# A depthwise 9x9 convolution after local attention: values kept in SBUF, bands cut into two 32-row blocks, four 32-column tiles in turn

**Trace summary.** How to read it: one execution, slowest core, us unless ns; L and a number is a source line. 1 busy time by engine, 2 the same in 40 slices (tenths; PEclk the granted TensorE clock), 3 DMA queues, 4 the chain that set the end, 5 groups by cost and what they waited for, 6 DMA issues and landing times. The chain is left out here.

```text
span 3655.2 us, 86177 instructions
## 1 busy us (share of the span) xinstructions
PE 3428.5 (94%) x30810; PEld 2187.6 (60%) x31168; DVE 2272.2 (62%) x2919; ACT 1771.5 (48%) x3078; POOL 2130.6 (58%) x2383
## 2 busy tenths in 40 slices
PE   6999999999998899999999997899995697999999
PEld 4566666666665466666666665566665696444444
DVE  6787878878775888788887884677660014222221
ACT  6555555555556555555555554455542230333332
POOL 5899999999997699999999997232230000000000
PEclk9999999999999999999999998999997799999999
DMA  2000000000001000000000001311219993010110
GB/s 69 2 13 6 11 6 6 11 6 11 6 8 39 10 7 11 6 6 11 6 11 6 6 13 49 86 52 54 65 44 194 205 194 136 23 35 23 35 34 17
DMA packets 251318, 140.08 MB, mean 38 GB/s; under 512 B 206016, under 2 KB 225088, under 8 KB 250176
## 3 DMA queue, kind: packets, MB, share of 16 engines
q1 hardware_dynamic: 244448, 112.66, 13.1%
q10 hardware_dynamic: 6752, 25.91, 2.9%
HBM read 104.97 MB, written 33.55 MB: 38 GB/s over the span
## 5 line engine op out<-in xcount | busy, mean ns | idle before, releaser
L430 POOL TENSOR_TENSOR p_low<-probs 128x384 bf16<-128x384 f32 x2048 | 1865.0, 933 | 199.6 <-ACT probs L340 116.5
L340 ACT ACTIVATE probs<-sT 128x512 f32<-128x512 f32 x2048 | 1112.0, 595 | 900.8 <-PE sT L197 900.0
L487 DVE TENSOR_REDUCE chunk_max<-s_max 128x1 f32<-128x1024 f32 x960 | 1174.2, 1223 | 376.3 <-PE s_max L187 370.2
L210 PE MATMUL acc<-g_sb,probs 128*128 128x129 bf16 x8192 | 861.8, 221 | 5.0 <-POOL p_low L430 4.4
L212 PE MATMUL acc<-g_sb,p_low 128*128 128x65 bf16 x8192 | 832.5, 193 | 0.0
L210 PEld LDWEIGHTS acc<-g_sb,probs 128*128 128x128 bf16 x8192 | 739.0, 98 | 132.0 <-POOL p_low L430 13.3
L212 PEld LDWEIGHTS acc<-g_sb,p_low 128*128 128x128 bf16 x8192 | 728.7, 98 | 120.2 <-issue 0.3
L197 PE MATMUL sT<-q,kl 128*128 (+1 forms) x2048 | 777.6, 380 | 19.1 <-issue 0.4
L196 PE MATMUL sT<-q,kh 128*128 (+1 forms) x1698 | 645.9, 380 | 0.2 <-ACT q L346 0.2
L187 PE MATMUL s_max<-kh,q 128*128 128x512 bf16 x1920 | 574.7, 381 | 6.7 <-DVE chunk_max L487 6.5
L493 DVE TENSOR_TENSOR p_low<-probs 128x256 bf16<-128x256 f32 x1024 | 527.5, 515 | 61.9 <-ACT probs L340 61.7
(11 more groups left out here) (107 smaller groups left out, 3007.1 us busy)
## 6 DMA issues: line engine op xcount, KB each, us to landing
band<-in_taps SPq DMA_DIRECT2D x128, 320.0 KB, 6.0
conv_v_sb<-v_scratch ACTq DMA_DIRECT2D x16, 1024.0 KB, 18.0
x_ring<-in_x SPq DMA_DIRECT2D x16, 512.0 KB, 3.7
x_res<-in_x SPq DMA_DIRECT2D x32, 256.0 KB, 2.8
x_scratch<-y SPq DMA_DIRECT2D x32, 256.0 KB, 2.2
window_x_in<-x_scratch SPq DMA_DIRECT2D x16, 512.0 KB, 3.8
v_scratch<-window_vt SPq DMA_DIRECT2D x512, 16.0 KB
o_scratch<-window_o_sb ACTq DMA_DIRECT2D x16, 512.0 KB, 3.0
```

Of the source, the lines that this page charges most:

```text
L210: nc.tensor.matmul(out, p_high[:, u % 4, cols], g_sb[:, 2 * u + k, :], start=u == 0 and k == 0 and t % 2 == 0, stop=False, skip_group_chec ...
L340: nc.scalar.activation(probs[:, u % 4, k * GROUP:(k + 1) * GROUP], sT[:, SCORE_BANK[j]], ACT.Exp).then_inc(exped, 1)
L430: last = nc.gpsimd.tensor_tensor(p_low[:, u % 4, cols], probs[:, u % 4, cols], p_high[:, u % 4, cols], ALU.subtract)
L487: nc.vector.tensor_reduce(chunk_max[:, p:p + 1], s_max[:].rearrange("p h n -> p (h n)"), X, ALU.max).then_inc(pair_free, 1)
```

**Starting point.**

| what | value |
|---|---|
| time, median of 3 runs | 3656.95 us (3648.59 to 3663.03) |
| the profiled execution: time and span | 3657.04 us, 3655.2 us |
| mean granted TensorE clock | 0.971 |
| TensorE busy, share of the span | 3428.5 us, 94% |
| convolution's matmul records (L1220) | 2560, first at 2775.0 us, last at 3017.9 us |
| band loads (L602) | 128 transfers of 320 KB |
| first copy of `gz` (L1230), length of one | 2783.12 us, 0.69 us |
| copies to `v_ch` (L1200) | 64 of 1.20 us, 2 a group |
| attention's 64x32 matmul records (L835), median of one | 0.216 us |
| loads of `osum` (L1251), 4 of 2048 KB, issue to landing | 8.1 to 23.1 us |
| value loads (L1187) | 16 transfers of 1024 KB |
| value stores (L726) | 512 transfers of 16 KB |
| DMA packets under 512 B | 206016 of 251318 |

**Computes.**

```python
qkv = (xw @ qkv_w.T + qkv_b).reshape(-1, N, 3, NH, hd).transpose(2, 0, 3, 1, 4)
q, k, v = (qkv[0] * SCALE, qkv[1], qkv[2])
...
out = jnp.einsum('whnm,whmd->whnd', attn, v).transpose(0, 2, 1, 3).reshape(-1, N, C)
v6 = v.reshape(B, nw, nw, NH, WS, WS, hd)
img = v6.transpose(0, 4, 1, 5, 2, 3, 6).reshape(B, H, W, C)
pad = GK // 2          # GK = 9, C = 256, H = W = 64, B = 2
img = jax.lax.conv_general_dilated(img, gaze_w, (1, 1), ((pad, pad), (pad, pad)),
          dimension_numbers=('NHWC', 'HWIO', 'NHWC'), feature_group_count=C) + gaze_b
gz = img.reshape(B, WS, nw, WS, nw, C).transpose(0, 2, 4, 1, 3, 5).reshape(B * nw * nw, N, C)
out = (out + gz) @ proj_w.T + proj_b
```

**Modification.** The values never leave SBUF. `window_part` writes each chunk's values by SBUF to SBUF transfers, 8 a chunk, into `v_sb`, which holds each image row once, batch b on partitions 64b to 64b+63, all 64 columns and 256 channels. In `conv_part` four copies per group, each of 64 partitions and 512 values, spread this out into `v_ch` (both batches, both column shifts): ScalarE does the two of batch 0, VectorE the two of batch 1. `v_ch` is zeroed once for its padding; the loads from HBM are gone. The banded matrix is cut into two blocks of 32 output rows. Only 36 of the 64 input rows have taps for a block, so each transfer brings 36 rows, each one run of 6,400 bytes, and the rest of the ring of bands is zeroed once, before the first band load. A group now has 80 float32 matmuls of 128 rows by 32 columns instead of 40 of 128 by 64, in an order that takes four column tiles in turn (channel half, block) where before five matmuls in a row went to one of two tiles. The channel order of v in the weights is the natural one.

```diff
--- before.py
+++ after.py
@@ -36,10 +36,13 @@
 PADW = W + GK - 1
-QC = P // 4
 GE = (GK + 1) // 2
 BANDS = 4
-LINE = 128
+BLK = H // 2
+BROWS = BLK + GK // 2
+PITCH = BLK + GK - 1
+LINES = KT * 4 * GE
+RUN = LINES * PITCH
 EPS = 1e-5
@@ -595,15 +598,17 @@
 def load_band(engine, taps, band, band_landed, n, s):
-    for kt in range(KT):
-        for half in range(2):
-            line = taps[bass.ds(kt * P + n * 4, 1), half, 0:1]
-            src = bass.AP(tensor=line.tensor, offset=line.offset, ap=[[1, H], [2 * LINE, 4 * GE], [1, H]])
-            engine.dma_start(band[64 * half:64 * half + 64, s, kt].rearrange("p c e h -> p (c e) h"),
-                             src).then_inc(band_landed[s], 16)
-def window_part(nc, x1, qkvw, bv, rpb, vec, ident, v_img, o_att, taps, band, band_landed):
+    for half in range(2):
+        for blk in range(2):
+            run = taps[bass.ds(n, 1), half, blk * (GK // 2):blk * (GK // 2) + 1]
+            rows = 64 * half + (H - BROWS if blk == 0 else 0)
+            engine.dma_start(band[rows:rows + BROWS, s, blk],
+                             bass.AP(tensor=run.tensor, offset=run.offset, ap=[[1, BROWS], [1, RUN]])).then_inc(
+                                 band_landed[s], 16)
+def window_part(nc, x1, qkvw, bv, rpb, vec, ident, v_sb, o_att, taps, band, band_landed):
     with ExitStack() as ctx:
...
@@ -695,7 +701,7 @@
         def v_col(h):
-            return (2 * (h % 4) + h // 4) * HD
+            return h * HD
         def qm_head(rows, kt, r):
@@ -716,35 +722,27 @@
                     :, :, bass.ts(i, CHUNK)]).then_inc(x_landed[k], 16)
-            def store(b, i, k):
-                sp.wait_ge(vt_ready, (b * CHUNKS + i) * 2 + 4)
-                rows = v_img[b].rearrange("q (r i) (s c) n -> i c r s q n", i=WS, c=WS)[bass.ds(i, 1)]
+            def store(n):
+                b, i = divmod(n, CHUNKS)
+                sp.wait_ge(vt_ready, n * 2 + 4)
                 for c in range(W // WS):
-                    half = slice(64 * (c % 2), 64 * (c % 2) + 64)
-                    for q in range(4):
-                        sp.dma_start(rows[0, c, :, :, q], vt[half, k, c // 2, 64 * q:64 * q + 64]).then_inc(
-                            v_stored[k], 16)
-            def pair(b, i, following):
-                for k in range(2):
-                    if following:
-                        sp.wait_ge(centered, b * CHUNKS + 2 * i + k + 2)
-                        load(following[0], 2 * following[1] + k, k)
-                    store(b, 2 * i + k, k)
+                    sp.dma_start(v_sb[64 * b + i:64 * b + 64:WS, c::WS], vt[64 * (c % 2):64 * (c % 2) + 64, n % 2, c // 2]
+                                 ).then_inc(v_stored[n % 2], 16)
             load(0, 0, 0)
             load(0, 1, 1)
+            sp.wait_ge(band_zeroed, 1)
             for s in range(BANDS):
                 load_band(sp, taps, band, band_landed, s, s)
-            for b in range(B):
-                with sp.Fori(0, CHUNKS // 2 - 1) as i:
-                    pair(b, i, (b, i + 1))
-                pair(b, CHUNKS // 2 - 1, (b + 1, 0) if b + 1 < B else None)
+            for n in range(TILES):
+                if n + 2 < TILES:
+                    sp.wait_ge(centered, n + 2)
+                    load((n + 2) // CHUNKS, (n + 2) % CHUNKS, n % 2)
+                store(n)
             for k in range(2):
-                sp.wait_ge(v_stored[k], 16 * 32 * (TILES // 2) + 1)
+                sp.wait_ge(v_stored[k], 16 * (W // WS) * (TILES // 2) + 1)
                 sp.wait_ge(o_stored[k], 16 * (TILES // 2) + 1)
@@ -754,6 +752,7 @@
                 pool.sem_inc(s, free)
+            nc.gpsimd.memset(band[:], 0.0).then_inc(band_zeroed, 1)
             with pool.Fori(0, TILES) as n:
...
@@ -1127,31 +1126,35 @@
             denominators(TILES - 1, 3)
-def conv_part(nc, v_img, taps, band, band_landed, gz):
+def conv_part(nc, v_sb, taps, band, band_landed, gz):
     with ExitStack() as ctx:
-        def sb(name, shape, dt=F32):
-            return ctx.enter_context(nc.sbuf_tensor("conv_" + name, shape, dt))
         def sem(name):
             return ctx.enter_context(nc.semaphore("conv_" + name))
-        v_sb = sb("v_sb", [P, 2, B, PADW, 2 * QC])
-        v_ch = sb("v_ch", [P, 2, KT, 4, B, PADW])
+        v_ch = ctx.enter_context(nc.sbuf_tensor("conv_v_ch", [P, 2, KT, 4, B, PADW], F32))
         conv = [ctx.enter_context(nc.psum_tensor(f"conv{k}", [P, 4, B * W], F32)) for k in range(2)]
         padding_done = sem("padding_done")
-        v_landed = [sem("v_landed0"), sem("v_landed1")]
-        v_split = sem("v_split")
+        split_first = sem("split_first")
+        split_second = sem("split_second")
         convolving = sem("convolving")
...
         gz_copied = sem("gz_copied")
-        PERQ = QC // 4
-        GROUPS8 = 4 * PERQ
+        GROUPS8 = P // 4
+        def channels(b, n):
+            return v_sb[64 * b:64 * b + 64].rearrange("p w (k c) -> p k c w", k=KT)[:, :, bass.ds(4 * n, 4)]
+        def apart(half, s, b):
+            at = GK // 2 - half
+            return v_ch[64 * half:64 * half + 64, s, :, :, b, at:at + W]
         block = ctx.enter_context(nc.Block())
@@ -1169,40 +1172,17 @@
                 pool.sem_inc(s, n)
...
+            nc.gpsimd.memset(v_ch[:], 0.0).then_inc(padding_done, 1)
         @block.scalar
         def _(act):
...
+            act.wait_ge(padding_done, 1)
+            with act.Fori(0, GROUPS8 // 2) as j:
+                for s in range(2):
+                    act.wait_ge(convolved, 2 * j + s + BANDS - 1)
                     for half in range(2):
-                        at = GK // 2 - half
-                        act.dma_start(v_sb[64 * half:64 * half + 64, q % 2, b, at:at + W],
-                                      v_img[b, q]).then_inc(v_landed[q % 2], 16)
-            act.wait_ge(padding_done, 2 * B)
-            load(0)
-            act.wait_ge(padding_done, 4 * B)
-            load(1)
-            for q in range(4):
-                act.wait_ge(v_landed[q % 2], 64 * (q // 2 + 1))
-                with act.Fori(0, PERQ // 2) as j:
-                    for s in range(2):
-                        act.wait_ge(convolved, q * PERQ + 2 * j + s + BANDS - 1)
-                        for kt in range(KT):
-                            src = v_sb[:, q % 2, :, :, kt * QC:(kt + 1) * QC].rearrange("p b w c -> p c (b w)")
-                            last = nc.scalar.activation(v_ch[:, s, kt].rearrange("p c b w -> p c (b w)"),
-                                                        src[:, bass.ds(8 * j + 4 * s, 4)], ACT.Identity)
-                        last.then_inc(v_split, 1)
-                if q + 2 < 4:
-                    act.wait_ge(v_split, (q + 1) * PERQ)
-                    load(q + 2)
+                        last = nc.scalar.activation(apart(half, s, 0), channels(0, 2 * j + s), ACT.Identity)
+                    last.then_inc(split_first, 1)
         @block.tensor
@@ -1210,24 +1190,44 @@
                     pe.wait_ge(band_landed[s], 64 * t + 64)
-                    pe.wait_ge(v_split, n + 1)
+                    pe.wait_ge(split_first, n + 1)
+                    pe.wait_ge(split_second, n + 1)
                     pe.wait_ge(gz_copied, n + 1)
...
                     for c in range(4):
-                        for kt in range(KT):
-                            for e in range(GE):
-                                last = nc.tensor.matmul(conv[s % 2][64 * kt:64 * kt + 64, c],
-                                                        band[:, s, kt, c, e], v_ch[:, s % 2, kt, c, :, 2 * e:2 * e + W],
-                                                        start=e == 0, stop=e == GE - 1)
+                        for e in range(GE):
+                            for kt in range(KT):
+                                line = (kt * 4 + c) * GE + e
+                                for blk in range(2):
+                                    rows = 64 * kt + BLK * blk
+                                    last = nc.tensor.matmul(conv[s % 2][rows:rows + BLK, c],
+                                                            band[:, s, blk, line * PITCH:line * PITCH + BLK],
+                                                            v_ch[:, s % 2, kt, c, :, 2 * e:2 * e + W],
+                                                            start=e == 0, stop=e == GE - 1)
                     last.then_inc(convolved, 1)
...
         def _(dve):
-            with dve.Fori(0, GROUPS8 // 2) as j:
+            def split(n, s):
+                dve.wait_ge(convolved, n + BANDS - 1)
+                for half in range(2):
+                    last = nc.vector.tensor_copy(apart(half, s, 1), channels(1, n))
+                last.then_inc(split_second, 1)
+            def collect(n, s):
+                dve.wait_ge(convolved, n + 1 + BANDS)
+                nc.vector.tensor_copy(gz[:, bass.ds(4 * n, 4)], conv[s][:]).then_inc(gz_copied, 1)
+            dve.wait_ge(padding_done, 1)
+            split(0, 0)
```

(62 more changed lines are left out.)

**Forecast.** The prediction took DMA transfers to bound the convolution: start at 2752 us, a first group of 8 us and 31 of 5.5 us save 88 us, the attention 5 us, 93 us together, giving 3564 us, range 3522 to 3615.

**Outcome.** Change in run time: -4.1%.

The changed kernel takes 3503.2 us (median of 4 runs, 3501.32 to 3506.11) against 3652.77 us before (4 runs). The ratio is 0.9589, 95% interval 0.9563 to 0.9616: 149 us faster. The forecast was faster too, but 3564 us with a range from 3522 us, so the gain was underrated by 56 us.

A forecast was written before the change was run, and what follows sets the result against it.

The forecast's parts named there:

- the sign: Whole kernel: faster with chance 0.91, the same 0.02, slower 0.07.
- the cause in the convolution: Convolution: bands and values keep DMA engines full at 188 GB/s, so 32 groups take 244 us, not 183.
- two terms: TensorE's time per convolution group, kept at 5.3 to 5.7 us, and the attention's possible return of 5 us.
- The convolution waits for transfers, which the change takes off the path: Convolution: bands shrink from 1.28 to 0.92 MB a group, 4.6 us at 200 GB/s, so transfers leave the path.
- A group keeps 5.3 to 5.7 us on TensorE: Convolution: 160 records on four tiles replace 80 on two, at 142 ns a record per tile; small tiles overlap.
- the strongest way to slower: Convolution: narrow tiles do not overlap, 71 ns a record, 11.4 us a group, about 3750 us; slower had chance 0.07.
- The attention may return 5 us: Attention: dropping 24 store issues of 0.6 us a chunk may return 5 of 11.8 us waited for input.
- The opening saves 23 us: Convolution's opening: only a memset and two copies, about 2 us each; TensorE starts near 2752 us, 23 us earlier.
- The sum: Convolution ends at 2931 us instead of 3019, 88 us less; with the attention's 5 us, 93 us together.

**Why the prediction was wrong: the sign and the cause in the convolution were right, two terms were far too small.**

The forecast was 3564 us, 93 us faster; measured were 3503.2 us, 149 us faster. The main cause of the gain is that the convolution fell from 242.9 to 151.4 us, and it took two things at once. It needs fewer bytes, 25.8 MB instead of 48.3 MB, so that transfers no longer set its pace; and its matmuls go to the column tiles in turn, so that TensorE, which then sets it, needs 4.36 us a group instead of 5.70 us. Of the 22.5 MB that are gone, 11.6 MB were values loaded back from HBM. Two bursts of them inside the convolution had kept the bands out and stretched two groups to 28 us each, 44 us more than two groups at the average 6.2 us of the others; so nearly half of the 91.5 us goes with the values staying in SBUF, as the trace has it. No run keeps the values in SBUF and the bands as they were. The second cause, 38 us, lies in the attention: the issues of SyncE's stores had been slow inside a loop, which the change also writes out.

1. *The convolution waits for transfers, which the change takes off the path.* Right, though its evidence did not show it: in the stretch it read, from 2783 to 2800 us, TensorE was busy for 17.00 of 17 us. Most of the wait came later, 38.7 of 41.0 us in the two bursts of value loads. With the order of the matmuls alone improved in the old kernel, a group that waited for nothing fell to 4.37 us, but the convolution only to 237.4 us, and the kernel gained 0.25% (0.10 to 0.41%). With the change made but all 64 rows of each band block loaded, the convolution took 230.2 us and the kernel 3586.9 us. That run moved 215 GB/s, at which the changed kernel's 0.92 MB a group would take 4.3 us, an estimate. Against the 4.36 us that TensorE needs in turn this is a narrow margin; by this estimate a still faster TensorE would gain little.

2. *A group keeps 5.3 to 5.7 us on TensorE, as each tile needs 142 ns a record (the profile has two records for each matmul) whatever the order.* This is the first step that failed, by 31 x (5.5 - 4.36) = 35 us. The 142 ns were an average over a pattern (ten records in a row on one of two tiles), read as a property of the tile. In turn, a tile takes 109 ns a record, on two tiles and on four. With the changed kernel's four tiles put back into runs of five matmuls, a group took 10.97 us and the kernel 3712.1 us. So what the prediction held to be the strongest way to slower, 71 ns a record on narrow tiles and about 3750 us, was close to what the narrow tiles do with the old order; what averts it is the order of three loops. The narrow tiles themselves gain TensorE nothing: the old 64-column tiles in turn also took 4.37 us a group. Why the old order gave 71 ns a record and not 109, which strict runs on one tile would give, no run here shows; nor does one separate the tile from the part of the PSUM bank that the five matmuls share.

3. *The attention may return 5 us for its 24 fewer store issues a chunk.* This is the second step that failed: the attention ended 38 us earlier. The issues were priced at the 0.6 us of the median, 19.9 us a chunk. Inside the loop, where each address was first worked out by two register instructions, 32 of them took 25.8 to 26.9 us, about 0.82 us each, longer than the 25.28 us of a chunk. So the load of x behind them came late, time after time, and TensorE, having waited 2 to 3 us, ran at a lower clock for a while: 0.94 granted over the attention instead of 0.99. Idle time was 14 of the 38 us, and 24 us were the same records taking longer. Writing out that loop in the old kernel, with its 32 stores to HBM, brought the chunks to 25.3 us and the kernel from 3649.2 to 3618.2 us; leaving 32 stores in the changed kernel, whose loop is written out, took 3506.8 us, 3.6 us more, which is not clear of the noise. It was not the target of the stores; 32 issues did harm only at their price in the loop. Whether 8 stores inside the old loop would have done as well, no run shows; at 0.82 us each they would take 6.6 us, an estimate far below a chunk.

4. *The opening saves 23 us, as no values have to come back from HBM.* Right in mechanism and near in size: TensorE idles 9.75 us instead of 34.80 us, and the gap between the two parts shrank by 25.1 us.

5. *The sum.* 93 us, plus 35 us for the group and 33 us for the attention, is 161 us; the span fell by 151 us. The remainder is small terms: TensorE's pauses in the convolution's third and fourth groups, which took 7.5 us more than two steady ones, 3.6 us more behind the convolution, and, the other way, 2 us that the opening saved beyond its 23. The profile names nothing that those pauses wait for, and their cause stays open.

The rows without taps deserve a word, since the change cuts them. They save nothing on TensorE, but without that cut the kernel takes 84 us more. One long run a row helps too: the same rows in runs of 128 bytes, though a fifth fewer bytes, cost 31 us. Against the old runs of 256 bytes, however, length gained little: bands alone moved 212 GB/s in those, and 215 GB/s in runs of 6,400 bytes.

Two pages of the Trainium skill bear on this. The page "TensorE: Matmul & The Clock Gate", section "The mechanism", says that matmuls start and end strictly in program order; by that rule, matmuls for an idle tile stay behind a run for a busy one, and the traces are in line with it, in that the order alone moved a record from 68.6 to 27.3 ns. The same section says that weight loads overlap matmuls in flight only when their row groups differ, and also that a load into the background weight buffer may go ahead. Here all four tiles span all 128 rows, and weight loads of 108 ns, each with its matmul, come every 27.3 ns; the measurement decides, loads for different column tiles overlap as well. The page "DMA: Bandwidth & Descriptors", section "Why a DMA increments its semaphore by 16 and not by 1", says that a transfer is spread over the largest number of engines, up to 16, that divides the slowest dimension of both its sides: 12 for 36 rows, 16 for 64. The DMA share of 0.76 with 36 rows and 1.02 with 64 fits that (12 of 16 are 0.75); the 0.91 of the 128-byte runs, 36 rows too, has to be read with care, as the share goes up to 1.25 in short runs. The rate went only from 209 to 215 GB/s, and 209 GB/s is what TensorE asked for, 0.92 MB every 4.4 us.

**What to carry to other kernels.**

Give matmuls on small tiles to the tiles in turn (a group took 4.36 us so, and 10.97 us in runs of five): the loop over tiles goes inside the loop over the accumulation, and an average time per record is not a property of a tile until two orders have been compared. Before a DMA queue's issues are priced by their median, compare their sum in each turn of the loop with the length of that turn, and see whether the turns whose addresses are constants are faster. A short wait of TensorE that comes back turn after turn can cost more than its own length (14 us of idle time went with 24 us of slower records here): look at the granted clock of the stretch. And a stage whose transfers are near their limit is to be read group by group: its average of 7.6 us hid groups of 5.7, of 6.2 and two of 28 us.

**What the runs showed of the hardware that was not expected.**

- Tiles of 128x32 and of 128x64 in turn both take 109 ns a record each with 128 float32 columns (27.3 ns on four, 54.6 ns on two); five matmuls (ten records) in a row on a tile give 68.6 ns on four tiles and 71 ns on two.
- 32 DMA issues took 25.8 to 26.9 us inside SyncE's loop, 20.7 to 21.0 us outside the loop in the same kernel, and 19.6 us with the loop written out, to the same target.
- Band transfers moved 215 GB/s in runs of 6,400 bytes and 212 GB/s in runs of 256 bytes, but 129 GB/s in runs of 128 bytes.
- Four loads of 1 MB, in packets of 16 KB, on ScalarE's queue all but stopped the bands' packets of 256 bytes on SyncE's queue: in 18 us 277 packets of the one (3.75 MB) and 282 of the other (0.07 MB) moved.
